# A three-step software pipeline in a decoder layer: moving the next block's transposes, scans and the last normalization to later steps

## The chip, the cores and the metric

The kernel runs on one core of one Trainium2 chip. The metric is the device time of one execution in microseconds, the median over the runs. An execution under the profiler gives the trace; its own device time stands beside its span below.

## The reference

One decoder layer over x of 16 x 256 tokens with 512 features, all in float32, in three stages, each followed by a layer norm:

```python
x = layernorm(x + attn(x))            # differential attention among the 16 heads of one token, then out @ Wo.T + bo
x = layernorm(x + xattn(x, ctx, ctx)) # r = decay * r + ctx * ctx along the sequence; out = x * r
x = layernorm(x + ffn(x))
def ffn(x):
    h = square(relu(x @ ternary(W_fc).T))               # 512 -> 2048
    h = h * rsqrt(mean(h * h, axis=-1) + eps)
    return h @ ternary(W_proj).T                        # 2048 -> 512
```

## The kernel before

The 4096 tokens are cut into 8 blocks of 512. Phase A (up to about 480 us) makes the attention for all blocks; phase B, which the change is in, runs one body for each block. Each engine has its own program, written out by hand, and they meet only at semaphores.

A body of phase B for block `i` has 16 steps `j`, one for each 128 of the 2048 hidden features. In every step:

- TensorE (PE) does `up(i, j)`, 8 matmuls of 128x512 into one of two banks of `ps_f` (line 670), and from step 3 on `down(i, j - 3)`, 8 matmuls into `ps_s` (line 686). The last three `down` follow step 15.
- ScalarE (ACT) does `hidden`: relu into `r_sb` (875), square into `h_sb` (881), a rounded copy `hh` (885), and then `hidden_square`, the squares of `h_sb` in `h_sq` (893), which needs the sum of two steps before.
- VectorE (DVE) does `hidden_lower`: `hl = h_sb - hh` (1201), which `down` needs, and `hidden_sum`: `h_acc += h_sq` (1212), for the previous step.

Among these steps stands the work of the next block (`prep`), of the block after the next (`ahead`), and of the block before (`fin`), in the steps that the lists `AT_CTX`, `AT_PROJ` and `AT_SCAN` name:

- `prep`, in the order of the data: `ctx_square` (ACT, 860); `out_project`, 12 matmuls for each of 4 tiles (PE, 621), each tile waiting until `add_projection` (DVE, 1133) has emptied the one bank of the tile before; `scan` (DVE, 1166) and `x1_norm`; `scan_transpose` (PE, 641) and `add_scan` (DVE, 1175 to 1181); `x2_norm`, a norm with a chain of small instructions and four large ones (DVE, 1146 to 1158); `x2_transpose` (PE, 655), then `x2_upper` (ACT, 866) and `x2_lower` (DVE, 1193), which make `x2h` and `x2l`, the input of the next body's `up`.
- `x2_transpose` of tiles 0 and 1 stands before `down(i, 11)`; that of tile 2 behind `down(i, 12)` and that of tile 3 behind `down(i, 13)`. Tile 2 takes the bank of tile 0, so it waits for `x2_lower` of tile 0: `pe.wait_ge(xx_lo, at(i, TT, t - 1))`. `x2_upper` waits until the last `up` of the body has read the old `x2h`.
- `fin`: `hidden_rms`, `add_hidden` (DVE, 1233 and 1236) and `out_norm` (DVE, 1146 to 1158), after which SyncE's queue (SP) stores the result tile `res`. ACT fills `res` again at the end of the body (945), once that store is through.
- `ahead`: SP loads `ot` and `cx`; `out_upper` (ACT, 853) and `out_lower` (DVE, 1128, 128x2048) prepare the next projection.
- When `x2_norm` is done, SP loads the next block's `xb` (1 MB), and GpSimd (POOL) adds the bias to it in four instructions (`add_bias`, 1391).

Body 0 has no `fin`, body 6 no `ahead`, body 7 only `fin`; bodies 1 to 5 are a loop with all three.

Of the kernel before, what the change touches and what calls it, by code (L numbers as in the profile page):

```python
# [34 lines left out]
TT = SB // P  # L35
# [7 lines left out]
HC = HID // P  # L43
# [16 lines left out]
def at(i, per, k):  # L60

    return i * per + k
# [7 lines left out]
def later(i):  # L70

    return not (isinstance(i, int) and i == 0)


def program(nc, x_in, xt_in, ctx_in, w_qkvo, bo, lq1, lq2, lk1, lk2, decay, fc_in, proj_in, out):
    x_t = x_in.rearrange("b s d -> (b s) d").rearrange("(i t p) d -> i p t d", i=NSB, p=P)
# [9 lines left out]
    with ExitStack() as stack:  # L86
        def sem(name):
            return stack.enter_context(nc.semaphore(name))
# [80 lines left out]
        xb = sb("x", "xb", [P, TT, D], F32)  # L169
# [56 lines left out]
        ot_ld, xb_ld, cx_ld = sem("ot_ld"), sem("xb_ld"), sem("cx_ld")  # L226
        ot_hi, ot_lo = sem("ot_hi"), sem("ot_lo")
        xb_bias = sem("xb_bias")
        cx_sq = sem("cx_sq")
# [7 lines left out]
        x2_done = sem("x2_done")  # L237
# [78 lines left out]


        LAG = 3
        AT_CTX = [0, 1, 2, 3]
        AT_PROJ = [2, 3, 4, 5]  # L320
        AT_SCAN = [7, 8, 9, 10]
        AT_OUT = 8

        def phase_b(eng, body):

# [10 lines left out]
        def _(sp):  # L336
# [6 lines left out]
            def hold(*waits):  # L343


                for n, (signal, value) in enumerate(waits):
                    if n and not isinstance(value, int):
                        sp.sem_inc(passed, 1)
                    sp.wait_ge(signal, value)
                if not isinstance(waits[-1][1], int):  # L350
                    sp.sem_inc(passed, 1)
# [107 lines left out]
            def load_first(i):  # L459
                sp.dma_start(cx[:], ctx_in[i]).then_inc(cx_ld, 16)  # L460
                ot_load(i)
# [30 lines left out]
            def body_b(i, prep, fin):  # L492
                if prep:

                    hold((ot_hi, i + 2), (ot_lo, i + 2), (cx_sq, at(i, TT, 2 * TT)))
                    load_first(i + 2)
                if fin:
                    hold((o2_done, at(i, TT, 0)))
                    sp.dma_start(out_t[i - 1], res[:]).then_inc(out_wr, 16)
                if prep:  # L500
                    hold((x2_done, at(i, TT, 2 * TT)))
                    sp.dma_start(xb[:], x_t[i + 2]).then_inc(xb_ld, 16)

            body_b(0, True, False)
            with sp.Fori(1, NSB - 2) as i:
# [10 lines left out]
        def _(pe):  # L516
# [218 lines left out]
            def body_b(i, prep, fin, ahead):  # L735
                for j in range(HC):
                    up(i, j)
                    if j == 0 and fin:
                        mean_square(i - 1)
                    if prep and j == HC - 2:  # L740
                        x2_transpose(i + 1, 0)
                        x2_transpose(i + 1, 1)
                    if j >= LAG:
                        down(i, j - LAG)
                    if prep:
                        if j in AT_PROJ:
                            out_project(i + 1, AT_PROJ.index(j))
                        if j in AT_SCAN:
                            scan_transpose(i + 1, AT_SCAN.index(j))
                if not prep:  # L750
                    down_last()
                    return
                for j in range(HC - LAG, HC):
                    if j < HC - 1:
                        x2_transpose(i + 1, j - HC + LAG + 2)
                    down(i, j)

            phase_b(pe, body_b)


        @block.scalar
        def _(act):
# [124 lines left out]
            def hidden_square(i, j):  # L887

                if j >= 2:
                    act.wait_ge(ha_done, at(i, HC - 1, max(j - 2, 1)))  # L890
                elif later(i):
                    act.wait_ge(ha_done, at(i, HC - 1, j - 1))
                nc.scalar.activation(h_sq[:, j % 2, :], h_sb[:, j % 4, :], ACT.Square).then_inc(hq_done, 1)  # L893
# [20 lines left out]
            def body_b(i, prep, fin, ahead):  # L914
                for j in range(HC):
                    if prep and j == HC - 1:
                        x2_upper(i + 1, 0)
                        x2_upper(i + 1, 1)
                        hidden_square(i, HC - 2)
                    hidden(i, j)  # L920
                    if prep and j == HC - 1:
                        x2_upper(i + 1, 2)
                        x2_upper(i + 1, 3)
                    if not prep or j != HC - 2:
                        hidden_square(i, j)
                    if prep:
                        if j == AT_OUT and ahead:
                            out_upper(i + 2)
                        if j in AT_CTX:
                            ctx_square(i + 1, AT_CTX.index(j))  # L930
                    if j == 6:
                        act.wait_ge(x2_done, at(i, TT, TT))
                        if fin:
                            act.wait_ge(o1_done, at(i, TT, 0))
                        else:
                            act.wait_ge(o_wr, at(NSB, 16, 0))
                        nc.scalar.activation(x2c[:], x2n[:], ACT.Copy).then_inc(x2_cp, 1)
                if prep:
                    act.wait_ge(f2_ps, at(i, HC, HC))
                if fin:  # L940
                    act.wait_ge(out_wr, 16 * i)
                for t in range(TT):
                    if not prep:
                        act.wait_ge(f2_tile, t + 1)
                    nc.scalar.activation(res[:, t, :], ps_s[:, t, :], ACT.Copy).then_inc(f2_ev, 1)

            phase_b(act, body_b)


        @block.vector  # L950
        def _(v):
# [171 lines left out]
            def out_lower(i):  # L1123
                v.wait_ge(ot_ld, at(i, 64, 64))
                v.wait_ge(ot_hi, i + 1)
                if later(i):
                    v.wait_ge(op_ps, at(i, TT, 0))
                nc.vector.tensor_tensor(otl[:], ot[:], oth[:].bitcast(F32), ALU.subtract).then_inc(ot_lo, 1)

            def add_projection(i, t):  # L1130
                v.wait_ge(op_ps, at(i, TT, t + 1))
                v.wait_ge(xb_bias, at(i, TT, t + 1))
                nc.vector.tensor_tensor(xb[:, t, :], proj_bank(i, t), xb[:, t, :], ALU.add).then_inc(y_done, 1)
                v.wait_ge(y_done, at(i, TT, t + 1))
                nc.vector.bn_stats(stats[:, t, :], xb[:, t, :]).then_inc(y_st, 1)
# [23 lines left out]
                                            ALU.subtract, ALU.mult).then_inc(done, 1)  # L1159

            def scan(i, chunks):
                for k in chunks:
                    v.wait_ge(cx_sq, at(i, TT, k + 1))
                    for b in range(SB // S):
                        piece = kv[:, k, b * S:(b + 1) * S]
                        nc.vector.tensor_tensor_scan(out=piece, data0=dec[:, k:k + 1].to_broadcast([P, S]),
                                                     data1=piece, initial=0.0, op0=ALU.mult,
                                                     op1=ALU.add).then_inc(scanned, 1)
# [115 lines left out]
            def body_b(i, prep, fin, ahead):  # L1284
                for j in range(HC):
                    if prep and j == HC - 1:
                        x2_lower(i + 1, 0)
                        x2_lower(i + 1, 1)
                    hidden_lower(i, j)
                    if j >= 2:  # L1290
                        hidden_sum(i, j - 1)
                    if fin:
                        if j == 0:
                            hidden_rms(i - 1)
                    if prep and j in AT_PROJ:
                        add_projection(i + 1, AT_PROJ.index(j))
                    if fin:
                        if j in (1, 3):
                            add_hidden(i - 1, j - 1)
                            add_hidden(i - 1, j)  # L1300
                        if j == 4:
                            out_norm(i - 1)
                    if prep:
                        if j in (3, 5):
                            scan(i + 1, range(j - 3, j - 1))
                        if j == 5:
                            x1_norm(i + 1)
                        if j in AT_SCAN:
                            add_scan(i + 1, AT_SCAN.index(j))
                        if j == 10:  # L1310
                            x2_norm(i + 1)
                        if j == 12 and ahead:
                            out_lower(i + 2)
                if prep:
                    x2_lower(i + 1, 2)
                    x2_lower(i + 1, 3)
                hidden_sum(i, HC - 1)
# [127 lines left out]
```

## Time and profile before

| | |
|---|---|
| median of 3 runs | 1161.44 us (1160.84 to 1165.71) |
| the profiled execution | 1160.84 us, span 1159.0 us |
| PE busy | 1042.1 us (90% of the span) |
| VectorE busy | 926.5 us (80%) |
| ScalarE busy | 565.7 us (49%) |
| GpSimd busy | 243.5 us (21%) |
| mean share of full TensorE clock | 0.956 |

Busy time says which engine is loaded on average; for a change inside one stage, the trace of that stage says what waits for what. A matmul's shown duration overlaps the next one's, so the distance between starts is its price. All times below are microseconds from the start of the span.

### The profile page before, as it was taken

How to read it: one execution, taken by the hardware profiler on the slowest of the kernel's cores; microseconds unless marked ns; L12 is line 12 of the kernel's file. 1: busy time of each engine (PE TensorE's matmuls, PEld its weight loads, DVE VectorE, ACT ScalarE, POOL GpSimd, SP SyncE). 2: the span in 40 equal slices, each digit the busy share in tenths (PEclk: the TensorE clock that was granted, in tenths of full speed). 3: DMA queues.
4: the chain of work that ended last, by engine and by line, in shares of the span. 5: the costliest groups of instructions: out<-in, count | busy, mean ns of one | idle time of the engine just before them, and what ended most of it. 6: DMA issues, size and time to landing. Idle time of an engine off the chain costs nothing.

```text
span 1159.0 us, 20344 instructions
## 1 busy us (share of the span) xinstructions
PE 1042.1 (90%) x6992; PEld 825.5 (71%) x7008; DVE 926.5 (80%) x1668; ACT 565.7 (49%) x866; POOL 243.5 (21%) x237
## 2 busy tenths in 40 slices
PE   6799999899998998443799999999999999999994
PEld 5577676676776776333688888888888888888883
DVE  4368888888888999968678797997979969789555
ACT  5323333343433342310656666575665675656672
POOL 5211252525252525050602002020020010200000
PEclk9899999999999999666799999999999999999997
DMA  7967696859596868786321311412114113100010
GB/s 279 279 159 174 141 239 142 238 140 241 140 244 143 205 148 203 199 239 227 122 42 37 74 37 36 109 36 67 42 36 109 36 34 74 37 34 4 1 37 36
DMA packets 165671, 139.71 MB, mean 121 GB/s; under 512 B 139872, under 2 KB 139872, under 8 KB 159456
## 3 DMA queue, kind: packets, MB, share of 16 engines
q1 hardware_dynamic: 94432, 113.57, 35.8%
q10 hardware_dynamic: 71168, 25.17, 8.6%
q8 instruction: 47, 0.77, 0.3%
q14 instruction: 24, 0.20, 0.1%
HBM read 82.09 MB, written 52.43 MB: 116 GB/s over the span
## 4 chain that ended last, share of the span: by engine, by line
PE 64%; DVE 20%; ACT 5%; issue 4%; DMA 3%; SPq 2%; POOL 1%; ACTq 1%; DVEq 0%; POOLq 0%
PE ps_f L670 20%; PE ps_s L686 19%; PE ps_f L533 9%; PE ps_o L621 7%; PE ps_s L550 5%; DVE row_sum L1012 2%; DVE sc L995 1%; DVE row_max L998 1%; DVE st L989 1%; SPq L389 1%; DVE o_sb L1045 1%; PE ps_f L621 1%; DVE st L1023 1%; DVE sc L993 1%; DVE xtl L961 1%
## 5 line engine op out<-in xcount | busy, mean ns | idle before, releaser
L670 PE MATMUL ps_f<-x2h,w 128*128 128x512 f32 x512 | 204.8, 400 | 1.6 <-DVE x2l L1193 1.6
L670 PE MATMUL ps_f<-x2l,w 128*128 128x512 f32 x512 | 201.4, 393 | 0.0
L686 PE MATMUL ps_s<-w,hh 128*128 128x512 f32 x500 | 196.6, 393 | 0.0
L686 PE MATMUL ps_s<-w,hl 128*128 128x512 f32 x500 | 194.9, 390 | 0.0
L533 PE MATMUL ps_f<-xth,wh 128*128 128x512 f32 x384 | 159.4, 415 | 12.9 <-DVE xtl L961 9.6
L1201 DVE TENSOR_TENSOR hl<-h_sb,hh 128x512 fp32r<-128x512 f32 x128 | 95.5, 746 | 94.5 <-ACT hh L885 94.4
L533 PE MATMUL ps_f<-xtl,wh 128*128 128x512 f32 x384 | 150.6, 392 | 0.0
L533 PE MATMUL ps_f<-xth,wl 128*128 128x512 f32 x384 | 150.6, 392 | 0.0
L550 PE MATMUL ps_s<-qbd,k 128*32 128x128 f32 x2048 | 125.1, 411 | 17.7 <-DMA qbd<-q_scr 17.4
L1391 POOL TENSOR_TENSOR xb<-xb,bob 128x512 f32<-128x512 f32 x32 | 47.4, 1512 | 430.5 <-DMA xb<-in_x 430.5
L550 PEld LDWEIGHTS ps_s<-qbd,k 128*32 128x32 f32 x2048 | 83.4, 147 | 54.1 <-DMA qbd<-q_scr 15.4
L875 ACT ACTIVATE r_sb<-ps_f 128x512 f32<-128x512 f32 x128 | 75.5, 590 | 92.6 <-PE ps_f L670 92.5
L670 PEld LDWEIGHTS ps_f<-x2h,w 128*128 128x128 f32 x512 | 97.5, 190 | 21.7 <-issue 1.9
L893 ACT ACTIVATE h_sq<-h_sb 128x512 f32<-128x512 f32 x128 | 79.4, 620 | 67.0 <-DVE h_acc L1212 67.0
L670 PEld LDWEIGHTS ps_f<-x2l,w 128*128 128x128 f32 x512 | 97.3, 190 | 19.6
L686 PEld LDWEIGHTS ps_s<-w,hh 128*128 128x128 f32 x500 | 93.9, 188 | 19.1
L686 PEld LDWEIGHTS ps_s<-w,hl 128*128 128x128 f32 x500 | 94.0, 188 | 19.0
L533 PEld LDWEIGHTS ps_f<-xth,wh 128*128 128x128 f32 x384 | 72.8, 190 | 39.8 <-issue 25.7
L1372 POOL TENSOR_TENSOR w_in<-w_in,gscale 128x512 f32<-128x512 f32 x32 | 52.8, 1649 | 229.2 <-DVE gscale L1072 214.9
L788 ACT ACTIVATE f_sb<-ps_f 128x512 f32<-128x512 f32 x64 | 38.3, 599 | 117.5 <-PE ps_f L533 115.9
L1212 DVE TENSOR_TENSOR h_acc<-h_acc,h_sq 128x512 f32<-128x512 f32 x112 | 84.1, 751 | 0.1
L881 ACT ACTIVATE h_sb<-r_sb 128x512 f32<-128x512 f32 x128 | 81.0, 632 | 6.4 <-ACT r_sb L875 2.8
(134 smaller groups left out, 1807.1 us busy)
## 6 DMA issues: line engine op xcount, KB each, us to landing
x_raw<-in_x_turned SPq DMA_DIRECT2D x8, 1024.0 KB, 7.5
q_scr<-f_sb ACTq DMA_DIRECT2D x32, 256.0 KB, 3.8
k_scr<-f_sb ACTq DMA_DIRECT2D x32, 256.0 KB, 2.6
w_scr<-w_in SPq DMA_DIRECT2D x16, 512.0 KB, 5.2
v_scr<-f_sb ACTq DMA_DIRECT2D x32, 256.0 KB, 5.6
k<-k_scr SPq DMA_DIRECT2D x8, 1024.0 KB, 8.0
qbd<-q_scr SPq DMA_DIRECT2D x128, 64.0 KB, 4.2
v<-v_scr SPq DMA_DIRECT2D x64, 128.0 KB, 5.6
```

Source lines behind the costliest of these rows:

```text
L533: last = nc.tensor.matmul(ps_f[:, n % 2, :], w[:, n // 4, k, cols], xx[:, par, k, :], start=(k == 0 and xx is xth and w is wh), stop=(k == ...
L550: last = nc.tensor.matmul(ps_s[32 * j:32 * (j + 1), 2 * (c % 2) + gq // 4, (gq % 4) * P:(gq % 4 + 1) * P], k2[:, :, g], qbd[:, :, :, g].re ...
L621: last = nc.tensor.matmul(proj_bank(i, t), a[:, k, rows], w[:, k, :], start=(k == 0 and w is woh and a is oth), stop=(k == KC - 1 and a is ...
L670: last = nc.tensor.matmul(ps_f[:, j % 2, :], w1[:, j // 2, k, (j % 2) * P:(j % 2 + 1) * P], xx[:, k, :], start=(k == 0 and xx is x2h), sto ...
L686: last = nc.tensor.matmul(ps_s[:, t, :], a[:, j % 4, t * P:(t + 1) * P], w2[:, j, :], start=(j == 0 and a is hh), stop=(j == HC - 1 and a ...
L875: nc.scalar.activation(r_sb[:], ps_f[:, j % 2, :], ACT.Relu).then_inc(r_done, 1)
L881: nc.scalar.activation(h_sb[:, j % 4, :], r_sb[:], ACT.Square).then_inc(h_done, 1)
L893: nc.scalar.activation(h_sq[:, j % 2, :], h_sb[:, j % 4, :], ACT.Square).then_inc(hq_done, 1)
L1201: nc.vector.tensor_tensor(hl[:, j % 4, :], h_sb[:, j % 4, :], hh[:, j % 4, :].bitcast(F32), ALU.subtract).then_inc(hl_done, 1)
L1212: nc.vector.tensor_tensor(h_acc[:], h_sq[:, 0, :] if j == 1 else h_acc[:], h_sq[:, j % 2, :], ALU.add).then_inc(ha_done, 1)
L1372: nc.gpsimd.tensor_tensor(w_in[:, half(r)], w_in[:, half(r)], gscale[:, half(r)], ALU.mult).then_inc(wt_md, 1)
L1391: nc.gpsimd.tensor_tensor(xb[:, t, :], xb[:, t, :], bob[:], ALU.add).then_inc(xb_bias, 1)
```

## The change

All of it is in phase B. For the next block, `ctx_square` and `scan_transpose`/`add_scan` move one step later, `scan` and `x1_norm` as well (steps 5 and 6 for 3 and 5, and `scan` now waits for all four squares), `x2_norm` goes from step 10 to 11, and the first two `x2_transpose` from behind `up(i, 14)` to behind `up(i, 15)`. `out_norm` goes from step 4 to step 12, behind `x2_norm`; `out_upper` from step 8 to 13 and `out_lower` from 12 to 13. On VectorE, `add_hidden` now stands ahead of `add_projection` in its step. On ScalarE, `hidden_square(i, 14)` goes back to its own step, ahead of the first `x2_upper`. SP issues the load of `xb` ahead of the store of `res`.

```diff
-        AT_CTX = [0, 1, 2, 3]
+        AT_CTX = [1, 2, 3, 4]
         AT_PROJ = [2, 3, 4, 5]
-        AT_SCAN = [7, 8, 9, 10]
-        AT_OUT = 8
+        AT_SCAN = [8, 9, 10, 11]
...
                     load_first(i + 2)
+                    hold((x2_done, at(i, TT, 2 * TT)))
+                    sp.dma_start(xb[:], x_t[i + 2]).then_inc(xb_ld, 16)
                 if fin:
                     hold((o2_done, at(i, TT, 0)))
                     sp.dma_start(out_t[i - 1], res[:]).then_inc(out_wr, 16)
-                if prep:
-                    hold((x2_done, at(i, TT, 2 * TT)))
-                    sp.dma_start(xb[:], x_t[i + 2]).then_inc(xb_ld, 16)
...
-                    if prep and j == HC - 2:
+                    if prep and j == HC - 1:
                         x2_transpose(i + 1, 0)
                         x2_transpose(i + 1, 1)
...
                         x2_upper(i + 1, 0)
                         x2_upper(i + 1, 1)
-                        hidden_square(i, HC - 2)
                     hidden(i, j)
                     if prep and j == HC - 1:
                         x2_upper(i + 1, 2)
                         x2_upper(i + 1, 3)
-                    if not prep or j != HC - 2:
-                        hidden_square(i, j)
+                    hidden_square(i, j)
                     if prep:
-                        if j == AT_OUT and ahead:
+                        if j == 13 and ahead:
                             out_upper(i + 2)
...
             def scan(i, chunks):
+                v.wait_ge(cx_sq, at(i, TT, TT))
                 for k in chunks:
-                    v.wait_ge(cx_sq, at(i, TT, k + 1))
...
                     if fin:
                         if j == 0:
                             hidden_rms(i - 1)
-                    if prep and j in AT_PROJ:
-                        add_projection(i + 1, AT_PROJ.index(j))
-                    if fin:
                         if j in (1, 3):
                             add_hidden(i - 1, j - 1)
                             add_hidden(i - 1, j)
-                        if j == 4:
+                        if j == 12:
+                            if prep:
+                                v.wait_ge(x2_done, at(i + 1, TT, TT))
                             out_norm(i - 1)
                     if prep:
-                        if j in (3, 5):
-                            scan(i + 1, range(j - 3, j - 1))
-                        if j == 5:
+                        if j == 13 and ahead:
+                            out_lower(i + 2)
+                        if j in AT_PROJ:
+                            add_projection(i + 1, AT_PROJ.index(j))
+                        if j in (5, 6):
+                            scan(i + 1, range(2 * j - 10, 2 * j - 8))
+                        if j == 6:
                             x1_norm(i + 1)
                         if j in AT_SCAN:
                             add_scan(i + 1, AT_SCAN.index(j))
-                        if j == 10:
+                        if j == 11:
                             x2_norm(i + 1)
-                        if j == 12 and ahead:
-                            out_lower(i + 2)
```

## Rows read from the trace of the kernel before

**Rows 1.** Busy time by body (columns: stretch, its length, busy time with count per engine).

```profile
784.40:858.70 74.30, 73.85 (x346) 60.91 (x345) 62.14 (x146) 47.09 (x79) 6.06 (x4) 1.00 0.20 56
```

**Rows 2.** Waits, 640 to 1084 us (columns: total, times, longest, in us).

```profile
PE ps_t L655 <- DVE x2l L1193: 2.6, 5, 0.6
```

**Rows 3.** Timeline of PE in body 3 (columns: start, us, engine, line, operation).

```profile
806.22 0.39 PE L621 MATMUL ps_o<-woh,oth 128*128 128x512 f32 x1
...
853.92 0.39 PE L686 MATMUL ps_s<-w,hh 128*128 128x512 f32 x1
854.15 0.39 PE L686 MATMUL ps_s<-w,hl 128*128 128x512 f32 x1
854.99 0.63 PE L655 MATMUL ps_t<-ident,x2n 128*128 128x128 f32 x4 [0.45 <-DVE x2l L1193]
```

**Rows 4.** Timeline of VectorE in body 3.

```profile
803.30 0.68 DVE L1133 TENSOR_TENSOR xb<-ps_o,xb 128x512 f32<-128x512 f32 x1
...
804.63 0.73 DVE L1233 SCALAR_TENSOR_TENSOR res<-res,h_rs,x2c 128x512 f32<-128x512 f32 x1
...
807.39 2.42 DVE L1166 TENSOR_TENSOR_SCAN kv<-dec,kv 128x256 f32<-128x256 f32 x4
...
812.25 0.17 DVE L1148 BATCH_NORM_AGGREGATE moments<-o_stats 128x2 f32<-128x6 f32 x1
...
816.68 0.68 DVE L1201 TENSOR_TENSOR hl<-h_sb,hh 128x512 fp32r<-128x512 f32 x1
...
838.32 0.68 DVE L1175 SCALAR_TENSOR_TENSOR xb<-ps_o,xb 128x512 f32<-128x512 f32 x1
...
840.32 0.18 DVE L1148 BATCH_NORM_AGGREGATE moments<-stats 128x2 f32<-128x6 f32 x1
...
844.94 0.68 DVE L1201 TENSOR_TENSOR hl<-h_sb,hh 128x512 fp32r<-128x512 f32 x1
...
847.35 2.28 DVE L1128 TENSOR_TENSOR otl<-ot,oth 128x2048 fp32r<-128x2048 f32 x1
849.56 0.68 DVE L1201 TENSOR_TENSOR hl<-h_sb,hh 128x512 fp32r<-128x512 f32 x1
```

**Rows 5.** Timeline of ScalarE: the relu of step 11 in body 3.

```profile
837.36 0.60 ACT L875 ACTIVATE r_sb<-ps_f 128x512 f32<-128x512 f32 x1 [0.42 <-PE ps_f L670]
```

**Rows 6.** Timeline of VectorE, then of GpSimd, 850 to 857 us.

```profile
851.08 1.46 DVE L1201 TENSOR_TENSOR hl<-h_sb,hh 128x512 fp32r<-128x512 f32 x1 [0.24 <-ACT hh L885]
852.46 1.78 DVE L1212 TENSOR_TENSOR h_acc<-h_acc,h_sq 128x512 f32<-128x512 f32 x1
854.16 0.68 DVE L1193 TENSOR_TENSOR x2l<-ps_t,x2h 128x512 fp32r<-128x512 f32 x1
...
850.57 6.06 POOL L1391 TENSOR_TENSOR xb<-xb,bob 128x512 f32<-128x512 f32 x4 [68.29 <-DMA xb<-in_x]
```

**Rows 7.** Timeline of VectorE, then of GpSimd, 560 to 563.2 us.

```profile
560.76 2.29 DVE L1128 TENSOR_TENSOR otl<-ot,oth 128x2048 fp32r<-128x2048 f32 x1 [0.71 <-ACT oth L853]
...
560.50 0.32 POOL L1354 TENSOR_TENSOR pt<-pt,o_ms 128x64 f32<-128x64 f32 x1
560.89 2.34 POOL L1355 TENSOR_TENSOR pt<-three_halves,pt 128x64 f32<-128x64 f32 x1
```

**Rows 8.** Stretches around two idle times of PE (third column from the end: granted clock).

```profile
50.00:52.00 2.00, 0.00 (x0) 0.00 (x0) 0.00 (x0) 0.00 (x0) 1.56 (x2) 0.74 0.96 256
...
60.00:62.00 2.00, 2.00 (x14) 1.36 (x6) 1.30 (x2) 0.00 (x0) 0.00 (x0) 0.70 0.52 123
...
576.00:578.00 2.00, 2.00 (x8) 1.59 (x7) 2.00 (x3) 0.00 (x0) 2.00 (x2) 0.65 0.97 270
...
580.00:582.00 2.00, 2.00 (x10) 1.65 (x9) 1.84 (x3) 0.02 (x1) 0.00 (x0) 0.99 1.26 259
```

**Rows 9.** Timeline of PE: the first matmul behind each of these idle times.

```profile
56.53 3.92 PE L550 MATMUL ps_s<-qbd,k 128*32 128x128 f32 x64 [8.44 <-DMA qbd<-q_scr]
...
575.50 0.50 PE L621 MATMUL ps_o<-woh,oth 128*128 128x512 f32 x1 [3.68 <-DVE xb L1133]
```

## The prediction

> **What bounds the kernel now.** I read the busy time by body first, then the waits, then the timelines of one body (body 3, about 74.4 us long), engine by engine. By body, PE is busy for 73.85 of 74.30 us at full clock, VectorE for 62.14 and ScalarE for 47.09 [rows 1]. The waits agree: over bodies 1 to 6 PE waits 2.6 us in all, in five places of at most 0.6 us, and always for `x2l` [rows 2]. So PE's own instruction stream sets the time of phase B, and a reordering can give back next to nothing: in the timeline `down(12)` issues its last matmul at 854.15, the next could start 0.23 later (the distance between starts, 853.92 to 854.15), at 854.38, and the transposes of tile 2 start at 854.99 [rows 3]. That is 0.61 us for each of bodies 1 to 5, 3.1 us in all, 0.26% of the time: the most the change can gain. What it can lose is larger: VectorE has 12 us of slack in a body of 74, and its work is in strict order. The question is where in the body that slack lies after the change.
>
> **PE's own order.** No matmul is added or removed. The eight groups of small transposes move, but up to the end of `down(12)` PE has done the same work in both kernels. So, unless it waits somewhere, it comes to tile 2 at 854.38 again.
>
> **One new wait early, 0.43 us.** `out_project` of tile 2 starts at 806.22 [rows 3] and needs `add_projection` of tile 1, which is done at 803.30 + 0.68 = 803.98 [rows 4]. Now the two `add_hidden` stand ahead of it in step 3. They cost 2.76 us (from 804.63 to the scan at 807.39, the same four instructions). VectorE comes to them 0.24 us earlier than before, because `ctx_square` no longer delays the relu of step 1. So the bank is empty at 803.98 - 0.24 + 2.76 = 806.50, and with the 0.15 us from the end of VectorE's work to PE's start (854.16 + 0.68 = 854.84 to 854.99 [rows 3, 6]) PE starts at 806.65, 0.43 us late. It holds for bodies 1 to 6. If something else hides it, it costs 0; PE then reaches tile 2 at 854.38 instead of 854.81.
>
> **When `x2_norm` ends now.** Its step is 11, so it comes behind `hidden_lower(11)`, which needs the relu of step 11. That relu starts at 837.36 [rows 5] and keeps its time within 0.1 us: ahead of it PE has one group of transposes less (about 0.4 us) and the new wait of 0.43. From relu to `hidden_lower` it takes 1.95 us, so VectorE begins step 11 at 839.3. Then come `hidden_lower` and `hidden_sum`, 0.60 each from start to start (844.94 to 847.35 are four of them [rows 4]), so `add_scan` of tile 3 starts at 840.5; it takes 2.0 up to the norm (838.32 to 840.32), and the norm takes 4.62 (840.32 to 844.94). `x2_norm` ends at 847.1, which is 2.2 us later than before. I followed VectorE through steps 5 to 10 by the same durations: the later `scan` and `x1_norm` end at 827.9, and it has caught up with ScalarE by step 9, so nothing of them reaches step 11.
>
> **The chain from there to PE.** VectorE must finish `x2_lower` of tile 0 before PE may transpose tile 2. Between the norm's end and that stand, in order: `hidden_lower(12)` and `hidden_sum(11)` 1.2; `out_norm`, 4.43 (812.25 to 816.68 [rows 4]); `hidden_lower(13)`, `hidden_sum(12)` 1.2; `out_lower`, 2.21 (847.35 to 849.56); `hidden_lower(14)`, `hidden_sum(13)` 1.2; `x2_lower` itself 0.68 [rows 6]. Sum 10.9, so it ends at 858.0 and PE starts at 858.15. PE is there at 854.81. **PE waits 3.35 us in each of bodies 1 to 5**, from VectorE's order alone. `out_norm` lay before at step 4, where VectorE had slack; this is what spends it in the wrong place. ScalarE isn't later than that: `hidden_square(14)` now stands ahead of `x2_upper` and waits for `hidden_sum(12)`, but even so `x2_upper` of tile 0 is some 3 us ahead of the turn of `x2_lower`.
>
> **GpSimd in that chain.** The load of `xb` starts when `x2_norm` is done. Before, the norm's last instruction ended at 845.03 and the bias additions began at 850.57 [rows 6], 5.5 us later; now they begin at about 852.7, which is when VectorE comes to `hidden_lower(13)` (847.1 + 1.2 + 4.43). They last 6.06 us in four instructions. Two VectorE instructions met them before: `hl` took 1.46 and `h_acc` 1.78 where 0.68 is usual, while `x2l`, which reads PSUM, took its 0.68 [rows 6]. The full meeting thus costs 1.1 us. Behind 852.7 now stand five instructions with both inputs in SBUF, one after another, so all four bias instructions find one to delay: 1.3 (a whole one) + 3 x 1.1 = 4.6 us. The waits go both ways: a small GpSimd instruction that took 0.32 us took 2.34 beside `out_lower` of 2.29 us [rows 7]. One might also spread the loss evenly: VectorE goes at 0.68/1.78 = 0.38 of its pace for 6.06 us and loses 3.75. I take 4.6, since the long `out_lower` in rows 7 kept its own duration. The bounds are 0 (the load lands after the chain) and 4.6. The Trainium skill ("SBUF — State Buffer", section "SBUF: two separate sides") says that VectorE with two SBUF inputs and GpSimd take the shared port pair as an exclusive lock for a whole instruction; by it the price is a wait for each GpSimd instruction, 4.6, against 3.75 by even shares, and rows 6 and 7 fit the lock.
>
> So `x2_lower` ends at 862.6, PE starts at 862.75 and has stood for 7.9 us.
>
> **The clock.** PE's granted clock doesn't survive such a gap. Behind an idle time of 8.44 us the matmuls restart at 56.53 [rows 9]; the clock had fallen from 2.4 to 1.2 GHz in the idle time (0.74 in the stretch 50 to 52, at 50.96) and came back in the stretch 60 to 62, whose 0.70 puts it at 61.2 [rows 8], 4.7 us behind the restart. After the gap of 3.68 us ended at 575.50 [rows 9] it was low for 3.4 us (576.6 to 580.0 by the same reckoning [rows 8]). At half clock half of the low time is lost: 4.7/2 = 2.35 after the nearer gap, 1.7 after the shorter. I take 2.35. Lower bound 0, upper 3.0 (a low stretch of 6 us, a guess above both).
>
> **The sum.** Bodies 1 to 5: -0.61 (the old wait) + 0.43 + 7.9 + 2.35 = +10.1 us, times 5 = 50.4. Body 6 has no `out_lower` and no load, so its chain is 10.9 - 2.21 = 8.7, ends at 855.8, and PE waits 855.95 - 854.81 = 1.1, plus 0.43: +1.6. It had no wait before. Body 0 has neither `out_norm` nor `add_hidden`: its chain is 6.5, with time to spare; 0. Body 7: `out_norm` of block 6 ends at about 1133, its store lands some 5 us later (5.4 for the load above), and ScalarE needs `res` only behind the last `down` tiles at about 1139; 0, covered by about 1 us. Together +52.0. The profiled execution had 1160.84 us, of which 1159.0 is span; it is the fastest of three with the median 1161.44, so the sum stands against either: 1160.84 + 52.0 = 1212.8. I say 1212.
>
> **Costed at nothing.** The store of `res` in bodies 1 to 5 starts at about 852.8 and lands before 859; ScalarE refills `res` after 869. `out_upper` at step 13 lies in ScalarE's slack, and the next `out_project` is over 20 us away. The load of `cx` and `ot`, issued by SP one step later, is used only at step 13 or in the next body. SP's new order holds nothing up: the load of `xb` comes ready first, and the store behind it doesn't wait for its landing.
>
> **Rivals.**
> *VectorE's order alone.* The load lands late, or the meetings with GpSimd don't add up, and the wait is 3.35 us. For it: only two full meetings are in each body of the trace. Against: 852.7 would have to be 860. Per body -0.61 + 0.43 + 3.35 = 3.2, and 1.7 more if so short a gap lets the clock fall (3.68 us did): 16 to 24 us with body 6's 1.6 on top, 1178 to 1187.
> *The chain fits and the change is neutral.* The decisive point is whether `x2_lower` of tile 0 ends by 854.7. That needs 3.3 us less on VectorE between relu 11 and there, e.g. if `x2_norm` came to run 3.3 us earlier than the relu of step 11 allows. Then -0.61 x 5 + 0.43 x 6 = -0.5 us: 1160 to 1161, and without the early wait too, 1158. For it: VectorE has 12 us of slack in a body. Against: the slack lies in steps 0 to 4, and the order is fixed.
> *More than I sum.* The low clock reaches on into the next body, or the bank waits of the transposes of tile 3 add up: 1 to 2 us more in each body, 1218 to 1223.
>
> **How the numbers follow.** A measurement here tells 0.5%, 5.8 us, from no change. The forecast (1196 to 1218, whose low end is without the clock or with even shares) has 0.65, VectorE's order alone 0.17, the neutral case 0.08, more than the sum 0.07, and 0.03 is left for a gain that I don't see. Of the neutral case I give 0.01 each to a result that comes out just over 0.5% slower or faster. The predicted time is that of the likeliest, 1212. The range leaves out the neutral case, the gain and half of what lies above: 1180 to 1222. Slower by over 0.5%: 0.65 + 0.17 + 0.07 + 0.01 = 0.90; within 0.5%: 0.08 - 0.02 = 0.06; faster: 0.03 + 0.01 = 0.04.
>
> **What would show it.** In the profile after, PE's longest waits should be `ps_t` L655 for `x2l` L1193, five of about 8 us and one of about 1 us, and a small one of `ps_o` L621 for `xb` L1133 of 0.4 us, six times. The bias additions should lie over `hidden_lower(13)` to `hidden_sum(13)`, and `out_norm` end just ahead of them. The granted clock should show 0.5 for some 5 us behind each wait, and a body of the loop should take about 84.5 us. If the body takes 77 to 80, the meetings or the clock were mis-sized; if 74, the chain was.

## The result and the profile after

The changed kernel takes 1195.2 us (median of 4 runs, 1192.8 to 1199.27) against 1161.45 us before: 2.7% slower, a ratio of 1.0269 with a 95% interval of 1.0236 to 1.0302, taken over all 13 executions on record (1188.92 to 1199.27 us). The forecast was slower, at 1212 us in a range of 1180 to 1222. The direction and VectorE's chain came out; the terms for GpSimd, the clock and body 0 did not: the change costs 34 us where 52 were summed.

PE's waits in the profile after, 640 to 1180 us (columns: total, times, longest), answer to [rows 2]:

```profile
PE ps_t L653 <- DVE x2l L1189: 17.2, 6, 3.2
...
PE ps_o L619 <- DVE xb L1129: 2.2, 5, 0.4
```

So bodies 1 to 5 wait 3.2 us each for `x2l`, and body 6 1.15 us. The early wait for the projection's bank is there too, in bodies 1 to 5. The timeline of PE in body 3 after, which answers to [rows 3]; a body's period is read between two `mean_square` (line 711), one near the start of each body:

```profile
808.71 0.95 PE L711 MATMUL ps_t<-ones,h_acc 128*128 128x1 f32 x8
...
826.68 0.50 PE L619 MATMUL ps_o<-woh,oth 128*128 128x512 f32 x1 [0.45 <-DVE xb L1129]
...
874.79 0.39 PE L684 MATMUL ps_s<-w,hl 128*128 128x512 f32 x1
878.39 1.08 PE L653 MATMUL ps_t<-ident,x2n 128*128 128x128 f32 x4 [3.22 <-DVE x2l L1189]
...
887.91 0.95 PE L711 MATMUL ps_t<-ones,h_acc 128*128 128x1 f32 x8
```

VectorE in the same body, then GpSimd; it answers to [rows 4, 6]:

```profile
865.48 1.92 DVE L1154 TENSOR_SCALAR x2n<-xb,moments,ln_rs 128x512 f32<-128x512 f32 x4
867.31 0.69 DVE L1197 TENSOR_TENSOR hl<-h_sb,hh 128x512 fp32r<-128x512 f32 x1
...
871.12 1.92 DVE L1154 TENSOR_SCALAR res<-res,moments,ln_rs 128x512 f32<-128x512 f32 x4
872.95 0.68 DVE L1197 TENSOR_TENSOR hl<-h_sb,hh 128x512 fp32r<-128x512 f32 x1
873.56 0.69 DVE L1208 TENSOR_TENSOR h_acc<-h_acc,h_sq 128x512 f32<-128x512 f32 x1
874.16 2.29 DVE L1124 TENSOR_TENSOR otl<-ot,oth 128x2048 fp32r<-128x2048 f32 x1
876.36 0.69 DVE L1197 TENSOR_TENSOR hl<-h_sb,hh 128x512 fp32r<-128x512 f32 x1
876.96 0.68 DVE L1208 TENSOR_TENSOR h_acc<-h_acc,h_sq 128x512 f32<-128x512 f32 x1
877.56 0.68 DVE L1189 TENSOR_TENSOR x2l<-ps_t,x2h 128x512 fp32r<-128x512 f32 x1
...
872.76 10.92 POOL L1388 TENSOR_TENSOR xb<-xb,bob 128x512 f32<-128x512 f32 x4 [68.59 <-DMA xb<-in_x]
```

From `x2_norm` (the next instruction starts at 867.31) to the end of `x2l` (878.24) are 10.93 us; the chain was summed to 10.9. But GpSimd, which asked at 872.76 as forecast, delays none of VectorE's instructions. It is GpSimd that pays: 10.92 us for four additions that took 6.06 before, and more than half of that is the first one (the same row, cut at 878):

```profile
872.76 6.02 POOL L1388 TENSOR_TENSOR xb<-xb,bob 128x512 f32<-128x512 f32 x1 [68.59 <-DMA xb<-in_x]
```

The granted clock around the same wait (third column from the end) answers to [rows 8]:

```profile
877.00:878.00 1.00, 0.00 (x0) 0.00 (x0) 1.00 (x3) 0.66 (x2) 1.00 (x1) 0.87 0.01 2
878.00:879.00 1.00, 0.60 (x3) 0.64 (x4) 1.00 (x3) 0.00 (x0) 1.00 (x2) 0.50 0.00 0
...
881.00:882.00 1.00, 1.00 (x5) 0.77 (x4) 0.00 (x0) 0.00 (x0) 1.00 (x2) 0.92 0.00 0
```

Behind the same wait of body 4, which ends at 957.60, it stays at full:

```profile
958.00:959.00 1.00, 1.00 (x8) 0.83 (x6) 1.00 (x3) 0.60 (x1) 1.00 (x1) 1.00 0.00 0
```

The profiled executions differ by 1195.2 - 1159.0 = 36.2 us of span. Read between the same matmuls of the two traces: 3.8 ahead of the first `up` (it starts at 560.69 for 556.93; in the eleven kernels below, whose phase A is the same, it starts between 555.8 and 560.9, so this is scatter), 4.8 in body 0, 25.9 in bodies 1 to 5, 1.7 in body 6, nothing in body 7 and behind it.

### The profile page after: what moved, and what is told of

The parts are those of the page before. It is cut to its first block, busy times and chain, and to the rows that moved or that the text cites. A ratio compares the mean times of both kernels' runs of the same rounds, so it can differ in the third digit from the quotient of the medians.

```text
span 1195.2 us, 20366 instructions
## 1 busy us (share of the span) xinstructions
PE 1057.2 (88%) x7008; PEld 834.0 (70%) x7008; DVE 920.7 (77%) x1668; ACT 569.1 (48%) x866; POOL 268.1 (22%) x237
## 4 chain that ended last, share of the span: by engine, by line
PE 47%; DVE 25%; ACT 10%; issue 8%; DMA 4%; SPq 3%; POOL 1%; ACTq 1%; DVEq 0%; POOLq 0%
PE ps_s L684 13%; PE ps_f L668 10%; PE ps_f L531 10%; PE ps_s L548 5%; PE ps_o L619 4%; DVE h_acc L1208 2%; SPq L388 2%; DVE res L1229 2%; DVE row_sum L1008 2%; ACT h_sb L879 2%; DMA w_in<-in_fc_turned 1%; ACT r_sb L873 1%; PE ps_f L619 1%; DMA w_scr<-w_in 1%; PE ps_o L569 1%
## 5 line engine op out<-in xcount | busy, mean ns | idle before, releaser
L684 PE MATMUL ps_s<-w,hh 128*128 128x512 f32 x500 | 201.7, 403 | 0.0
L684 PE MATMUL ps_s<-w,hl 128*128 128x512 f32 x500 | 199.2, 398 | 0.0
L1197 DVE TENSOR_TENSOR hl<-h_sb,hh 128x512 fp32r<-128x512 f32 x128 | 92.2, 720 | 101.7 <-ACT hh L883 100.1
L1388 POOL TENSOR_TENSOR xb<-xb,bob 128x512 f32<-128x512 f32 x32 | 71.5, 2264 | 436.8 <-DMA xb<-in_x 436.8
L684 PEld LDWEIGHTS ps_s<-w,hh 128*128 128x128 f32 x500 | 97.2, 194 | 20.0
L684 PEld LDWEIGHTS ps_s<-w,hl 128*128 128x128 f32 x500 | 96.8, 194 | 19.9
L531 PEld LDWEIGHTS ps_f<-xth,wl 128*128 128x128 f32 x384 | 73.4, 191 | 16.5
```

Source lines behind the costliest of these rows:

```text
L531: last = nc.tensor.matmul(ps_f[:, n % 2, :], w[:, n // 4, k, cols], xx[:, par, k, :], start=(k == 0 and xx is xth and w is wh), stop=(k == ...
L684: last = nc.tensor.matmul(ps_s[:, t, :], a[:, j % 4, t * P:(t + 1) * P], w2[:, j, :], start=(j == 0 and a is hh), stop=(j == HC - 1 and a ...
L1197: nc.vector.tensor_tensor(hl[:, j % 4, :], h_sb[:, j % 4, :], hh[:, j % 4, :].bitcast(F32), ALU.subtract).then_inc(hl_done, 1)
L1388: nc.gpsimd.tensor_tensor(xb[:, t, :], xb[:, t, :], bob[:], ALU.add).then_inc(xb_bias, 1)
```

## The experiments

**out_norm back at step 4** (`norm_step4`), all else as in the change:

```diff
-                        if j == 12:
-                            if prep:
-                                v.wait_ge(x2_done, at(i + 1, TT, TT))
+                        if j == 4:
                             out_norm(i - 1)
```

> The changed kernel with out_norm back at step 4; all its other edits stay. Theory (out_norm in VectorE's chain between x2_norm and x2_lower makes the waits): the chain shrinks by 4.43 us, the five waits of 3.2 us and the one of 1.15 us go, the granted clock stays at full in bodies 1 to 6, and only the 0.45 us at the projection of tile 2 and body 0 are left: 1164 to 1170 us. Rival (the later x2_norm and the transposes behind up(15) make the waits): the waits stay at 2 us or more and the time stays above 1185 us.

1174.27 us, ratio 1.0089 (1.006 to 1.0119). The wait of 3.2 us is gone; 0.28 stays in bodies 1, 3 and 5 and about 1.4 in 2 and 4. The theory holds for the waits: `out_norm` in the chain is what made the 3.2 us. The time is 4 us above its range, since a second bank wait of 0.3 us appears, in bodies 2 and 4 GpSimd gets between, and body 0 keeps its 2.4 us wait. Timeline of PE:

```profile
711.24 0.63 PE L653 MATMUL ps_t<-ident,x2n 128*128 128x128 f32 x4 [0.28 <-DVE x2l L1189]
...
737.41 0.50 PE L619 MATMUL ps_o<-woh,oth 128*128 128x512 f32 x1 [0.43 <-DVE xb L1129]
744.37 0.50 PE L619 MATMUL ps_o<-woh,oth 128*128 128x512 f32 x1 [0.30 <-DVE xb L1129]
...
787.87 0.63 PE L653 MATMUL ps_t<-ident,x2n 128*128 128x128 f32 x4 [1.38 <-DVE x2l L1189]
```

**out_norm back at step 4 and add_projection first** (`norm4_proj_first`):

```diff
+                    if prep and j in AT_PROJ:
+                        add_projection(i + 1, AT_PROJ.index(j))
                     if fin:
                         if j == 0:
                             hidden_rms(i - 1)
...
-                        if j in AT_PROJ:
-                            add_projection(i + 1, AT_PROJ.index(j))
```

> The changed kernel with out_norm back at step 4 and add_projection ahead of add_hidden again. Theory: PE's wait of 0.45 us at the projection of tile 2 goes in bodies 1 to 6, so it is 2.7 us faster than the kernel that has only out_norm moved back: 1161 to 1167 us. Rival (a wait at that place is made up later in the body): no difference between the two.

1165.23 us, ratio 1.0025 (1.0007 to 1.0044). Both bank waits go, and the bodies of the loop take 74.2 us, against 75.5 to 76.6 with `out_norm` alone moved back. A wait at that place isn't made up later. But over the five bodies of the loop the two traces differ by 8.9 us, three times the 2.7 that I expected: the second bank wait goes as well, and so does GpSimd's delay of 1.1 us in bodies 2 and 4.

**out_norm at step 12 alone** (`only_norm_late`), in the kernel before (SP's two transfers change places as in the change, not shown):

```diff
-                        if j == 4:
+                        if j == 12:
+                            if prep:
+                                v.wait_ge(x2_done, at(i + 1, TT, TT))
                             out_norm(i - 1)
```

> The kernel before with out_norm at step 12 (and the load of xb issued ahead of the store of res, as in the change) and nothing else of the change. Theory: VectorE ends x2_norm at the old time and then has 844.94 + four short instructions 2.4 + out_norm 4.43 + out_lower 2.21 + four short ones 2.4 + x2_lower 0.68 = 857.1 against PE's 854.4, so PE waits about 2.8 us in bodies 1 to 5, with or without low clock behind it: 1172 to 1190 us. Rival (out_norm's place costs only together with the later x2_norm): waits under 1 us and 1160 to 1165 us.

1196.93 us, ratio 1.027 (1.0241 to 1.0299): this edit by itself costs what the whole change costs, above my range and not by the route that I expected. PE waits 4.9 us, not 2.8. VectorE in body 1 of this kernel, then PE:

```profile
703.27 3.87 DVE L1158 TENSOR_SCALAR res<-res,moments,ln_rs 128x512 f32<-128x512 f32 x4
707.06 3.37 DVE L1128 TENSOR_TENSOR otl<-ot,oth 128x2048 fp32r<-128x2048 f32 x1
710.36 1.75 DVE L1201 TENSOR_TENSOR hl<-h_sb,hh 128x512 fp32r<-128x512 f32 x1
712.03 0.68 DVE L1212 TENSOR_TENSOR h_acc<-h_acc,h_sq 128x512 f32<-128x512 f32 x1
...
714.66 1.09 PE L655 MATMUL ps_t<-ident,x2n 128*128 128x128 f32 x4 [4.93 <-DVE x2l L1193]
```

Here the meeting with GpSimd costs 4.1 us: `out_norm`'s four instructions take 3.87 for 1.92, `otl` 3.37 for 2.28, `hl` 1.75 for 0.68. What is left of the wait, 0.8 us, is less than my 2.8, because VectorE, rid of `out_norm` at step 4, ends `x2_norm` 1.9 us earlier (54.2 us behind `mean_square` in the next kernel, 56.1 before).

**The same with GpSimd held back** (`norm_late_bias_behind`):

```diff
                 if prep:
+                    if later(i):
+                        pool.wait_ge(xx_lo, at(i, TT, TT))
                     for t in range(TT):
                         add_bias(i + 1, t)
```

> The kernel before with out_norm at step 12 alone (the load of xb ahead of the store), and GpSimd's additions held back behind x2_lower. Without that hold it waited 4.9 us in five bodies. Theory (4.1 us of that are VectorE instructions that took longer beside GpSimd: 1.96 in out_norm's four, 1.1 in out_lower, 1.1 in hidden_lower): the waits shrink to 0.8 us, no low clock, 1162 to 1168 us. Rival (the wait is out_norm's place alone): the waits stay near 4.9 us and the time near 1197.

1163.7 us, ratio 1.0015 (1.0005 to 1.0025). The wait is 0.80 us and the clock stays up. So of `out_norm`'s late place about 32 us hang on GpSimd (405.6 us for the five bodies of the loop against 373.5): 4.1 us a body, and some 2.3 us a body of low clock behind it. In the changed kernel it is otherwise, as the next run shows; there `out_norm` and the later `x2_norm` together overfill the chain. The first alone leaves a wait of 0.80 us, the second alone one of 0.25 us (`norm4_proj_bias_behind` below), and both make 3.2. VectorE in body 1, then PE in body 2:

```profile
703.72 1.92 DVE L1158 TENSOR_SCALAR res<-res,moments,ln_rs 128x512 f32<-128x512 f32 x4
705.56 2.28 DVE L1128 TENSOR_TENSOR otl<-ot,oth 128x2048 fp32r<-128x2048 f32 x1
...
785.68 0.63 PE L655 MATMUL ps_t<-ident,x2n 128*128 128x128 f32 x4 [0.80 <-DVE x2l L1193]
```

**Is GpSimd in the changed kernel's time?** (`bias_short`):

```diff
-                nc.gpsimd.tensor_tensor(xb[:, t, :], xb[:, t, :], bob[:], ALU.add).then_inc(xb_bias, 1)
+                nc.gpsimd.tensor_tensor(xb[:, t, 0:8], xb[:, t, 0:8], bob[:, 0:8], ALU.add).then_inc(xb_bias, 1)
```

> The changed kernel with GpSimd's bias additions cut to 8 of 512 columns; the bias of the other columns is left out. Theory (in bodies 1 to 5 GpSimd costs the chain nothing, in body 0 it costs the 2.4 us wait and its low clock): waits of 3.2 us stay in bodies 1 to 5, body 0 loses its wait: 3 to 5 us less than the changed kernel, 1186 to 1194 us. Rival (my prediction's price for the meetings holds in part): the waits of bodies 1 to 5 shrink too, below 1180 us.

1186.58 us, ratio 1.0222 (1.0182 to 1.0263). The waits of bodies 1 to 5 stay at 3.2 us, and body 0 takes 81.0 us for 87.9, with a wait of 0.24 for 2.4. GpSimd costs the changed kernel nothing in the loop and a few us in body 0: 2.1 us of wait and 1.6 us of low clock behind it. The other 3.1 us of the difference in body 0 were there ahead of GpSimd's additions, at the first bank wait and in the clock behind it, which scatter. That body, after the change, VectorE and then PE:

```profile
634.53 1.78 DVE L1197 TENSOR_TENSOR hl<-h_sb,hh 128x512 fp32r<-128x512 f32 x1
636.24 1.75 DVE L1208 TENSOR_TENSOR h_acc<-h_acc,h_sq 128x512 f32<-128x512 f32 x1
...
638.74 1.04 PE L653 MATMUL ps_t<-ident,x2n 128*128 128x128 f32 x4 [2.38 <-DVE x2l L1189]
```

**When does GpSimd get between?** Three kernels held its additions back until later points in the changed kernel: `bias_in_lower` waits for `ha_done`, `at(i, HC - 1, -3)`, `bias_on_square14` for `hq_done`, `at(i, HC, -1)`, `bias_on_upper0` for `xx_hi`, `at(i, TT, 1)`:

```diff
                 if prep:
+                    if later(i):
+                        pool.wait_ge(hq_done, at(i, HC, -1))
```

> The changed kernel, with GpSimd's bias additions held back until hidden_sum(12) is done, so that the first begins as out_lower begins, 1.4 us later than now. In the changed kernel they began beside the last instruction of out_norm or hidden_lower(13) and delayed no VectorE instruction; in its body 0 they began inside out_lower and delayed three. Theory (a GpSimd instruction that arrives inside the long out_lower gets the port at its end, and then every second turn): hidden_lower(14) and hidden_sum(13) take 1.7 to 1.8 us each, x2_lower ends 2.2 us later, PE waits 5.4 us in bodies 1 to 5: 1204 to 1214 us. Rival (back-to-back VectorE work keeps the port whenever GpSimd arrives): all VectorE durations stay 0.68 us, waits 3.2 us, 1190 to 1199 us.

> The changed kernel, with GpSimd's bias additions held back until hidden_square(14) of ScalarE is done, about 0.8 us into out_lower instead of 0.25 us before or 0.27 us into an instruction of VectorE. Theory (a GpSimd addition that arrives within the first 0.3 us of a VectorE instruction with two SBUF inputs loses to the whole row of them, one that arrives later gets the port next and then every second turn): hidden_lower(14) and hidden_sum(13) take 1.7 to 1.8 us each in bodies 1 to 5, PE waits 5.3 us for x2l there instead of 3.2: 1200 to 1214 us. Rival (back-to-back VectorE work always wins): all 0.68 us, waits 3.2 us, 1189 to 1199 us.

> The same, with the additions held back until x2_upper of tile 0 is done, about 1.3 us into out_lower. Theory: as there, two VectorE instructions at 1.7 to 1.8 us and waits of 5.3 us, 1200 to 1214 us. Rival: waits 3.2 us, 1189 to 1199 us.

They took 1191.85 us (ratio 1.0276, 1.0237 to 1.0315), 1187.49 (1.0219, 1.0198 to 1.0239) and 1187.71 (1.0221, 1.0177 to 1.0264). All three are below the ranges of their theories, and the last two 1.5 us below the range of the rival as well (two executions each). In bodies 1 to 5 of all of them the wait is 3.2 us and VectorE's instructions ahead of `x2l` keep their durations, with the additions asked for 0.2 to 0.3, 0.9 and 1.4 us into `out_lower`'s 2.3. So the moment of arrival doesn't decide as I had it. Body 0 is different: there GpSimd did get in, behind `out_lower` when it asked 1.95 us into it (`bias_in_lower`, PE waits 2.4 us) and behind `hl` (`bias_on_square14`, 1.3 us). No addition of bodies 1 to 5 asked in the last 0.9 us of `out_lower`, so that stretch stays untried there. VectorE and GpSimd in body 2 with the additions asked for 0.9 us into `out_lower`:

```profile
787.52 2.28 DVE L1124 TENSOR_TENSOR otl<-ot,oth 128x2048 fp32r<-128x2048 f32 x1
789.72 0.68 DVE L1197 TENSOR_TENSOR hl<-h_sb,hh 128x512 fp32r<-128x512 f32 x1
...
788.45 3.68 POOL L1388 TENSOR_TENSOR xb<-xb,bob 128x512 f32<-128x512 f32 x1 [69.24 <-ACT h_sq L891]
```

**out_lower out of the chain** (`lower_step15`):

```diff
-                        if j == 13 and ahead:
-                            out_lower(i + 2)
...
+                        if j == HC - 1 and ahead:
+                            out_lower(i + 2)
```

> The changed kernel with out_lower moved from step 13 to step 15, behind x2_lower of tiles 0 and 1: out_norm stays at step 12. Theory: the chain is shorter by 2.21 us, so the wait of 3.2 us shrinks to about 1.0 us in bodies 1 to 5 like the 1.15 us of body 6, too short to bring the clock down: 1168 to 1176 us. Rival (the loss is not the sum of what stands in the chain): the wait doesn't follow, time above 1185 us.

1188.76 us, ratio 1.0208 (1.0175 to 1.0241). The wait shrank to 1.15 us as the chain's sum has it, but the time didn't follow, and is in the rival's range for a reason that neither text names: `out_lower` (3.4 us beside GpSimd) now delays `x2_lower` of tile 3, and the next body's first `up` waits for that. Behind these two waits the clock fell in two of the five bodies, for 6.8 and 3.4 us:

```profile
713.68 0.63 PE L653 MATMUL ps_t<-ident,x2n 128*128 128x128 f32 x4 [1.16 <-DVE x2l L1189]
...
722.21 0.49 PE L668 MATMUL ps_f<-x2h,w 128*128 128x512 f32 x1 [1.94 <-DVE x2l L1189]
```

**The kernel before with GpSimd held back** (`before_bias_behind`; the same two lines as above):

> The kernel before, with GpSimd's bias additions held back until x2_lower of all four tiles is done (bodies 0 to 5). Theory (the old wait of 0.45 to 0.6 us comes from the two VectorE instructions that take 1.46 and 1.78 us beside GpSimd): PE's five waits for x2_lower go and nothing else moves: 3 us less, 1158 to 1159 us, a gain under 0.5%. Rival (the wait comes from ScalarE's x2_upper, which runs at 852.8): no change, 1161 us.

1158.66 us against 1164.29 for the kernel before beside it, ratio 0.9954 (0.9936 to 0.9972): the fastest version of the study. PE has no wait for `x2l` left, and the loop's bodies take 73.7 us for 74.4. That is 3.4 of the 5.6 us, as much as I expected; the traces don't show the rest:

```profile
715.08 0.95 PE L713 MATMUL ps_t<-ones,h_acc 128*128 128x1 f32 x8
...
788.78 0.94 PE L713 MATMUL ps_t<-ones,h_acc 128*128 128x1 f32 x8
```

**norm4_proj_first with GpSimd held back** (`norm4_proj_bias_behind`):

> The changed kernel with out_norm at step 4, add_projection ahead of add_hidden, and GpSimd's additions held back behind x2_lower in bodies 0 to 5. Theory (what is left of the loss is GpSimd beside the chain, most of it in body 0, whose PE waits 2.4 us and then has the low clock): no waits for x2l, body 0 back to 83.2 us from 87.0 and the others to 73.7 from 74.2: 1157 to 1160 us, as fast as the kernel before with the same hold. Rival (the transposes one step later cost something of their own): 2 us or more above that.

1161.02 us, ratio 0.9984 (0.9971 to 0.9998). Body 0 is back to 84.1 us, but the loop's bodies stay at 74.2 with 0.25 us of wait for `x2l`, against 73.7 and no wait in `before_bias_behind`. The rival is right here: with the later `x2_norm` the chain is just too long, by 0.45 us in each body, 2.2 us in all.

## Why the prediction was right or wrong

*PE is the bound, and a reordering can give little.* Right: even without any wait for `x2l` a body takes 73.7 us of 74.4 (`before_bias_behind`).

*The early bank wait, 0.43 us.* Right in place and cause (`norm4_proj_first` takes it away). The trace shows 0.45 us of idle time; from start to start tile 2 is 0.60 us late (17.97 us behind `mean_square` for 17.37), and the 12 matmuls behind it lose another 0.15 or so. It was forecast for bodies 1 to 6 and is there in five: in body 6 tile 2 is 0.2 us late.

*The end of `x2_norm` and the chain of 10.9 us.* Right: 10.93 us measured, and the wait of 3.22 us shown is 3.38 from start to start, since the last matmul's duration overlaps it; 3.35 was forecast. `x2_norm` itself ended 2.5 us later than before and not 2.2 (58.6 us behind `mean_square` for 56.1), but PE came later too, by 0.8 us and not 0.43, so the two misses cancel in the wait. Body 6 was summed to +1.6 us and came to +1.7. `norm_step4` shows that `out_norm` is what fills the chain.

*GpSimd, 4.6 us in each of bodies 1 to 5.* Wrong, and the largest miss of the sum: the price was 0 there. I read the meeting of [rows 6] as a rule of turns, so that four additions would find one VectorE instruction each. The rows show what that reading left out: VectorE stood idle for 0.24 us before `hl`, when the first addition had already been asked for, so GpSimd got in where VectorE asked for nothing. The changed kernel has no such idle time there. VectorE kept its pace through five instructions and GpSimd stood still, until the first `x2l`, which reads PSUM. The price itself is real: it is 4.1 us a body in `only_norm_late`. I had taken 0 as the lower bound only for a load that lands late, not for a meeting that VectorE wins. The Trainium skill ("SBUF — State Buffer", section "SBUF: two separate sides") has the one that starts first hold the shared port pair for its whole instruction; the first addition, 6.02 us long here for 1.42 before, agrees that the loser stands still.

*The clock, 2.35 us.* The term was for a gap of 7.9 us; after the real gap of 3.2 us it isn't a fixed price. The bodies 1 to 5 take 80.7, 79.5, 79.2, 77.9 and 80.7 us with the same waits. Body 4 (77.9) has full clock throughout, bodies 2 and 3 are at half clock for 3.4 us, bodies 1 and 5 for about 7. On average that is 1.7 us over the undisturbed body. The half-clock stretch of 3.4 us behind the gap of 3.68 us [rows 8, 9] gave 1.7 us as well; the forecast went by the gap of 8.44 us.

*Body 0, 0.* Wrong: +4.8 us. There GpSimd does delay VectorE, by 2.2 us in two instructions ahead of `x2l`; PE waits 2.4 us, 2.5 from start to start, and loses 1.6 us to the low clock behind it. The other 0.7 us is a longer low stretch behind the first bank wait (6.8 us for 3.4). That wait itself is longer too (5.07 us for 3.68; it scatters from 2.9 to 5.2 over the kernels) but costs nothing: tile 2 starts 18.6 us behind the body's first `up` in both kernels. The prediction put body 0 at nothing because its chain of 6.5 us has time to spare, and asked of GpSimd only in bodies 1 to 5.

*The sum.* Per body of the loop: -0.61 for the old wait, +0.8 for the bank and the matmuls behind it, +3.38 from start to start for the new one, +1.7 for the clock are 5.3; measured 25.9 over five, 5.2 each. The rival "VectorE's order alone", priced at 1178 to 1187 and held at 0.17, is what the loop did; body 0, the bank wait in full and 3.8 us of scatter before phase B put the profiled execution above that. So 1195.2 lies inside my range in part by luck: the likeliest case was wrong in its largest term (23 us for GpSimd, measured 0 in the loop), and body 0, which I had at nothing, and the scatter ahead of phase B put back 8.6 us of it. The low end of the forecast's 1196 to 1218 needs both no clock term and even shares; either alone gives 1201 or 1209.

What stays open: what lets GpSimd get between. Where an idle time of VectorE or `x2l` came next, its first addition got in there. The other cases of the kept traces fall into three kinds by where VectorE was when that addition asked. In `out_lower` or `hl`, at most two instructions behind an idle time of 1.36 us or more: it got in before the next instruction and delayed it, 8 of 8 (six body 0s, and bodies 2 and 4 of `norm_step4`; the short additions in body 0 of `bias_short` delayed nothing). In the first or second of `out_norm`'s four large instructions (`only_norm_late`): the same, 5 of 5. In the last of them, or in `hl` or `out_lower` behind it: it stood still until the first `x2l`, 30 of 30 (bodies 1 to 5 of the changed kernel, `bias_short`, `lower_step15` and the three above). The length of VectorE's row doesn't tell the last two kinds apart, since it had run for about 10 us without a pause in both. This is a regularity of these traces; no kernel was built to test it. Body 0 of the changed kernel, VectorE and then GpSimd, is of the first kind:

```profile
632.32 2.29 DVE L1124 TENSOR_TENSOR otl<-ot,oth 128x2048 fp32r<-128x2048 f32 x1 [1.36 <-issue]
...
634.01 1.76 POOL L1388 TENSOR_TENSOR xb<-xb,bob 128x512 f32<-128x512 f32 x1 [51.48 <-DMA xb<-in_x]
```

Having got in, GpSimd took every second turn in those places, but in body 3 of the changed kernel its second addition stood still again (2.45 us for 1.3) while `hl` and `h_acc` kept their 0.68.

## What to carry to other kernels

Where one engine is the bound and another has slack, ask not how much slack but where: sum what stands in that engine's program between the last input and the result that the first engine waits for, and compare with the time at which it comes there. That sum was good to 0.1 us for the changed kernel: 4.4 us more work in it and a start 2.5 us later gave a wait of 3.2 us a body, while 12 us of slack lay elsewhere. Price a meeting of two engines at a shared port from zero to full, and if one can be held back behind the chain at no cost, do that: one wait in GpSimd's program was worth 0.5% in the kernel before and about 32 us where `out_norm` stood late. In a row of the trace, look also at the idle time in front of the two that met: a meeting that began in an idle time says little about one in a full row.

## What the runs showed of the hardware

Four additions of GpSimd that ask while VectorE issues instructions without PSUM inputs back to back cost VectorE either nothing (GpSimd's first then takes 6.0 us for 1.4) or about 1.0 to 1.1 us each, in the same loop with other neighbours. `x2l`, which reads PSUM, kept its 0.68 us beside GpSimd in every trace. A PE gap of 3.2 us was followed by no low clock, by 3.4 us of it or by about 7 us, within one execution; this scatter, up to 2.8 us a body, is of the size of the spread of the changed kernel's runs (1188.92 to 1199.27 us). The gap of 2.4 us in body 0 was followed by 3.4 us of low clock in three kernels and by none in a fourth (`bias_in_lower`).
